# A recurrent layer with experts: the DMA program in another order, the block inverse in padded rows, two expert tiles moved

**Trace summary.** One profiled execution on the slowest core, in us unless ns is written; L12 is line 12 of the kernel. 1 busy time (PEld: TensorE's weight loads), 2 busy tenths in 40 slices (PEclk: granted clock), 3 DMA queues, 4 the chain that ended last, 5 costly groups with the idle time before them and its releaser, 6 DMA issues.

```text
span 418.0 us, 10713 instructions; the slowest of 8 cores (405.8 to 418.0 us)
## 1 busy us (share of the span) xinstructions
PE 327.3 (78%) x3926; PEld 275.3 (66%) x3926; DVE 230.0 (55%) x676; ACT 226.2 (54%) x750; POOL 142.9 (34%) x178
## 2 busy tenths in 40 slices
PE   7358759579669458978969698888988996898874
PEld 7346548468457346766858587676877886787763
DVE  2779764365597525479937275995634631233321
ACT  2226744354444415786666577675765554556331
POOL 3211736265245405424334344614144101012131
PEclk9555987898896959997989799999889999999998
DMA  6204758385661745234055706145031334000011
GB/s 196 83 1 39 204 99 143 119 172 82 160 143 72 129 113 123 66 90 124 5 81 88 133 18 130 39 98 101 4 93 45 67 52 77 3 16 15 15 37 39
DMA packets 68756, 34.62 MB, mean 83 GB/s; under 512 B 45528, under 2 KB 62560, under 8 KB 68704
## 3 DMA queue, kind: packets, MB, share of 16 engines
q1 hardware_dynamic: 68128, 33.04, 37.2%
q10 hardware_dynamic: 576, 0.89, 0.7%
HBM read 27.29 MB, written 6.63 MB: 81 GB/s over the span
## 4 chain that ended last, share of the span: by engine, by line
PE 38%; DMA 17%; DVE 16%; issue 12%; ACT 7%; SPq 6%; POOL 4%; DVEq 0%; POOLq 0%; ACTq 0%
PE bank L491 5%; PE bank L702 4%; PE bank L729 4%; DMA w_z<-in_W_z 3%; DVE inv_col L1354 3%; DMA moe_comb<-comb_scratch 3%; DVE conv L1232 3%; DVE elim L1352 3%; DMA cum<-cum_rows_scratch 2%; DMA x_tok<-in_x 2%; PE bank L743 2%; PE bank L535 2%; SPq L378 2%; ACT big L1007 2%; PE bank L637 2%
## 5 line engine op out<-in xcount | busy, mean ns | idle before, releaser
L1232 DVE SCALAR_TENSOR_TENSOR conv<-bank,conv_w,conv 128x256 f32<-128x256 f32 (+3 forms) x128 | 82.3, 643 | 29.3 <-ACT conv L946 22.3
L946 ACT ACTIVATE conv<-bank,conv_w 128x512 f32<-128x512 f32 (+1 forms) x48 | 29.5, 615 | 52.9 <-PE bank L491 52.0
L491 PE MATMUL bank<-xh,w_lo 128*128 128x512 f32 (+1 forms) x96 | 45.5, 474 | 4.9 <-DVE conv L1232 4.9
L1619 POOL TENSOR_TENSOR kk<-kk,half 128x4 f32<-128x4 f32 x16 | 17.0, 1065 | 73.5 <-DVE kk L1246 73.5
L743 PE MATMUL bank<-xnT,moe_w 128*128 128x256 f32 x112 | 32.9, 446 | 8.6 <-DMA moe_w<-in_moe_w 8.6
L491 PE MATMUL bank<-xl,w_hi 128*128 128x512 f32 (+1 forms) x96 | 38.4, 400 | 0.0
L491 PE MATMUL bank<-xh,w_hi 128*128 128x512 f32 (+1 forms) x96 | 38.2, 398 | 0.0
L1639 POOL TENSOR_TENSOR rs<-rs,half 128x2 f32<-128x2 f32 x16 | 11.1, 697 | 75.8 <-DVE rs L1329 75.8
L743 PEld LDWEIGHTS bank<-xnT,moe_w 128*128 128x128 f32 x112 | 24.6, 227 | 14.1 <-DMA moe_w<-in_moe_w 9.9
L1573 POOL TENSOR_TENSOR w_lo<-w_raw,w_hi 128x768 fp32r<-128x768 f32 x16 | 29.2, 1824 | 12.8 <-ACT w_hi L935 12.8
L535 PE MATMUL bank<-big 128*128 128x128 f32 (+1 forms) x128 | 28.2, 346 | 5.5 <-DVE big L1270 5.5
(11 more groups left out here) (189 smaller groups left out, 855.4 us busy)
## 6 DMA issues: line engine op xcount, KB each, us to landing
w_raw<-in_W_heads SPq DMA_DIRECT2D x14, 384.0 KB, 5.9
moe_w<-in_moe_w SPq DMA_DIRECT2D x14, 384.0 KB, 6.4
decay<-eg_rows_scratch SPq DMA_DIRECT2D x16, 256.0 KB, 4.9
masked_scratch<-big SPq DMA_DIRECT2D x16, 256.0 KB, 4.4
cum<-cum_rows_scratch SPq DMA_DIRECT2D x16, 128.0 KB, 6.6
w_z<-in_W_z SPq DMA_DIRECT2D x16, 128.0 KB, 3.9
w_out<-in_W_out SPq DMA_DIRECT2D x16, 128.0 KB, 2.6
inv_t<-inv_t_scratch SPq DMA_DIRECT2D x16, 64.0 KB, 2.5
```

The lines of the kernel that those rows point to most:

```text
L491: last = nc.tensor.matmul(PJ[m % 2][:, 0:WIN - n0], x[:, a % NSPLIT, col:col + P], y[:, k, n0:WIN], start=(i == 0), stop=(i == len(parts) ...
L946: nc.scalar.activation(ACC[:, ACC_AT[j]:ACC_AT[j] + n], PJ[m % 2][:, skip:skip + n], ACT.Copy, scale=scale).then_inc(S["t0"], 1)
L1232: nc.vector.scalar_tensor_tensor(out=acc, in0=src, scalar=w, in1=acc, op0=ALU.mult, op1=ALU.add).then_inc(S[name], 1)
L1619: nc.gpsimd.tensor_tensor(kk[:, unit(a2)], kk[:, unit(a2)], half[:, 0, :], ALU.pow).then_inc(S["kp"], 1)
```

**Starting point.**

| what | value |
|---|---|
| time, median of 3 (range) | 421.25 us (418.01 to 421.32) |
| profiled execution | 419.89 us; span of its slowest core 418.0 us, of all cores 405.8 to 418.0 |
| busy on that core | TensorE 327.3, VectorE 230.0, ScalarE 226.2, GpSimd 142.9 us |
| granted TensorE clock | 0.51 of full from 30 to 40 us, 0.76 from 60 to 80, 0.79 from 120 to 160, 0.92 from 160 to 200 |
| VectorE busy from 120 to 160 us | 21.89 of 40 us |
| x loaded, first chain piece | 2.11 us, for 8.21 us |
| TensorE idle for z weights (line 702) | 4.3 us |
| writes of inverse blocks | 8 of 64 KB each by column and 8 by row, median 4.2 and 3.0 us to landing |

**Task.**

```python
xn = layernorm(x)                                  # x: 4 x 512 x 256
mixed = silu(causal_conv4(xn @ W_qkv))             # 16 heads, q, k, v of 128
q, k = l2norm(q) * 128 ** -0.5, l2norm(k)
beta = sigmoid(xn @ W_b); g = -exp(A_log) * softplus(xn @ W_a + dt_bias)
for t in tokens:                                   # per head, state S is 128 x 128
    S = S * exp(g[t])
    delta = (v[t] - k[t] @ S) * beta[t]
    S = S + outer(k[t], delta); o[t] = q[t] @ S
o = o * silu(xn @ W_z)
s = (o * rsqrt(mean(o * o) + eps) * norm_weight) @ W_out
comb = top2 of softmax(xn @ gate_w), 8 experts     # hidden 176 each, shared hidden 352
ffn = sum_e comb[e] * (silu(xn @ w_gate[e]) * (xn @ w_up[e])) @ w_down[e] + shared expert
out = x + s * silu(ffn)
```

**Change tried.** SyncE's list is reordered: in step t the decays of head t+1 are issued (before: t+2), then the Gram block reads, the inverse read-backs, expert weights of the tiles that begin in step t+1, z weights, head weights, routing rows; last in the step stand the inverse blocks' writes and the masked Gram matrix. The decay and cumulative rows have semaphores of their own. The inverse is spread on VectorE into rows of 32 padded with zeros (tiles `XPT` and `XPI`, 128 x 16 x 32; a 0/1 column per partition parity chooses the half) and written in one contiguous transfer each, so the zero fill of the scratch at the start is gone. The first merge (`merge(mg, 1)`) moves from slot 5 to slot 3, ahead of the value transposes, which now wait for all its evictions; the query transposes lose their wait. x is loaded by SyncE and ScalarE in turn. Expert tiles 0 to 11 begin one step earlier (two a step from step 1 on), tiles 12 and 13 take steps 7 and 8, one each; routing rows are written in step 0. Some small tiles share memory, identity constants are built in step 3, and a fourth buffer holds routing rows.

```diff
@@ -56,7 +56,8 @@
 ELIM_AT = {}
-COMB_STEP = 1
+COMB_STEP = 0
+ONES_STEP = 3
 SLOTS = 6
@@ -81,8 +82,8 @@
     for m in range(NHT):
-        t = 2 + m // 2
-        if m % 2 == 0:
+        t = 1 + m // 2 if m < 12 else m - 5
+        if m % 2 == 0 or m > 11:
             at = {"up": (t, 0), "gate": (t, 1), "hidden": (t, 2), "weigh": (t, 3), "down": (t, 4)}
@@ -126,7 +127,7 @@
-NRAW, NSPLIT, NMOE, NCBB, NOG, NT64, NTD, NWZ, NE_, AHEAD = 3, 2, 4, 3, 4, 3, 3, 4, 3, 1
+NRAW, NSPLIT, NMOE, NCBB, NOG, NT64, NTD, NWZ, NE_, AHEAD = 3, 2, 4, 4, 4, 3, 3, 4, 3, 1
 WARM = 24
@@ -205,6 +206,7 @@
+    combT, zer, ones64, D64 = OG[0:NE, 2], OG[0:NH * NCH, 3, 0:P], OG[0:NH * NCH, 3, P:2 * P], DP[0:NH * NCH, 0, 0:NH * NCH]
     SG, H, CBB = YT, OG, sb("moe_comb", [P, NCBB, OWN])
@@ -309,6 +311,10 @@
         return C_AT_STEP.get(t + 2)
+
+    def tiles_up(t):
+
+        return sorted(m for (u, s), m in TICK_AT["up"].items() if u == t)
@@ -341,7 +347,7 @@
                 sp.dma_start(CUM[:, a % NE_], D["cum_rows"].rearrange("r t -> (r t)")
-                             [a * WIN + PRE * P:(a + 1) * WIN].partition_broadcast(P)).then_inc(S["eb"][a % NE_], 16)
+                             [a * WIN + PRE * P:(a + 1) * WIN].partition_broadcast(P)).then_inc(S["qc"][a % NE_], 16)
@@ -373,55 +379,60 @@
                         sp.wait_ge(S["td"][i], 32 * len(range(i, GH * (g - 1), NTD)))
-                for name, x in (("inv_t", XT), ("inv", XI)):
-                    for v in range(2):
-                        sp.dma_start(bass.AP(tensor=D[name].tensor, offset=(g % 2) * GH * NCH * P * BL + v * SB * (BL + 1),
-                                             ap=[[BL * BL, P // 2], [BL, SB], [1, SB]]), x[v:P:2]).then_inc(S["xd"], 16)
+                for name, x in (("inv_t", XPT), ("inv", XPI)):
+                    sp.dma_start(D[name][g % 2].rearrange("h c (q j) i -> (h c q) (j i)", j=SB),
+                                 x[:].rearrange("p j i -> p (j i)")).then_inc(S["xd"], 16)
...
                 g, h = divmod(n, GH)
-                sp.wait_ge(S["xd"], 64 * (g + 1))
+                sp.wait_ge(S["xd"], 32 * (g + 1))
                 if n >= NTD:
...
-            for c in range(NCH):
+            for c in range(0, NCH, 2):
                 sp.dma_start(X[:, c, :], D["x"][P * c:P * c + P, :]).then_inc(S["x"][c], 16)
...
             load(2)
-            sp.wait_ge(S["zt"], 1)
-            for name in ("inv_t", "inv"):
-                sp.dma_start(D[name].rearrange("b h c p i -> (b h c p i)").rearrange("(p n) -> p n", p=P),
-                             BIG[:, RING - 1, 0:2 * GH * NCH * BL]).then_inc(S["zd"], 16)
...
             decays(0)
-            decays(1)
             back = 0
...
                 up, p, p1, f, f1, yq, yh = heads_of_c(t)
-                mg = head_of_m(t)
-                if t < NMOE:
-                    load_experts(t)
-                if live(A_AT_STEP.get(t + 2)):
-                    decays(A_AT_STEP[t + 2])
-                if t == COMB_STEP:
-                    sp.wait_ge(S["cc"], 1)
-                    sp.dma_start(D["comb"], combT[:]).then_inc(S["cd"], 16)
-                    comb_rows(0)
-                    comb_rows(1)
+                if live(a0):
+                    decays(a0)
+                if live(A_AT_STEP.get(t - 2)):
+                    blocks_in(A_AT_STEP[t - 2])
+                while back in M_STEP and M_STEP[back] <= t + AHEAD and back // GH in [ELIM_DONE[d] for d in ELIM_DONE if d[0] < t]:
+                    blocks_back(back)
+                    back += 1
+                for m in tiles_up(t + 1):
+                    if m % 2 == 0:
+                        load_experts(m)
                 for gate in gates_at(t + 1):
...
                         sp.dma_start(WZ[:, gate % NWZ], D["W_z"][gate]).then_inc(S["wz"][gate % NWZ], 16)
+                if live(a0) and a0 + NRAW - 1 < NH:
+                    load(a0 + NRAW - 1)
+                for m in tiles_up(t + 1):
+                    if m % 2:
+                        load_experts(m)
+                if t == COMB_STEP:
+                    sp.wait_ge(S["cc"], 1)
+                    sp.dma_start(D["comb"], combT[:]).then_inc(S["cd"], 16)
+                for m in tiles_up(t + 1):
+                    if m < NEXP_T:
+                        comb_rows(m)
                 if live(yq):
@@ -430,27 +441,14 @@
                     sp.dma_start(XO, D["x"][WIN - OWN:WIN].rearrange("(c p) d -> p c d", p=P)).then_inc(S["gx"], 16)
-                while back in M_STEP and M_STEP[back] <= t + AHEAD and back // GH in [ELIM_DONE[d] for d in ELIM_DONE if d[0] < t]:
+                for d in ELIM_DONE:
+                    if d[0] == t:
+                        blocks_out(ELIM_DONE[d])
+                if live(a2):
+                    masked_out(a2)
+                if t in [d[0] for d in ELIM_DONE]:
                     blocks_back(back)
                     back += 1
-                if live(a2) and a2 % GH:
-                    blocks_in(a2 - 1)
-                for s in range(SLOTS):
-                    if s == 3 and live(a2):
-                        masked_out(a2)
-                        if a2 % GH == GH - 1:
-                            blocks_in(a2)
-                    m, done = TICK_AT["up"].get((t, s)), TICK_AT["down"].get((t, s))
-                    if live(m) and m + 2 < NEXP_T:
-                        comb_rows(m + 2)
-                    if live(done) and done + NMOE < NHT:
-                        load_experts(done + NMOE)
-                    if (t, s) in ELIM_DONE:
-                        blocks_out(ELIM_DONE[t, s])
-                        blocks_back(back)
-                        back += 1
-                if live(a0) and a0 + NRAW - 1 < NH:
-                    load(a0 + NRAW - 1)
             sp.wait_ge(S["res"], 1)
@@ -503,12 +501,10 @@
-            def turn_q(a, t):
+            def turn_q(a):
                 pe.wait_ge(S["si"], 3 * a + 2)
...
                     pe.wait_ge(S["ve"], a)
-                if merged(t):
-                    pe.wait_ge(S["me"], 6 * merged(t))
                 for c in range(OCH):
@@ -517,7 +513,7 @@
                 if live(mg):
-                    pe.wait_ge(S["mr"], mg + 1)
+                    pe.wait_ge(S["me"], 6 * mg + 6)
                 for c in range(NCH):
@@ -555,8 +551,6 @@
                     pe.wait_ge(S["mr"], n + 1)
-                    if live(a2):
-                        pe.wait_ge(S["ve"], a2 + 1)
                     for c in range(NCH):
@@ -825,8 +819,8 @@
                     level(up, 1, None)
-                if live(a2):
-                    turn_v(a2, mg)
+                if live(mg):
+                    merge(mg, 1)
                 tick(t, 3)
@@ -835,28 +829,28 @@
                     grams(a2, (3,))
+                if live(a2):
+                    turn_v(a2, mg)
                 if live(yh):
                     turn_y(yh, f, up, 0)
-                if t == COMB_STEP:
-
-                    pe.wait_ge(S["cb"], 1)
-                    for c in range(OCH):
-                        last = nc.tensor.transpose(B_p[0:NE, chunk(c)], CB[:, c, :], ident[:])
-                    last.then_inc(S["ct"], 1)
                 tick(t, 4)
...
                     level(up, 2, yh)
-                if live(mg):
-                    merge(mg, 1, a2, None)
                 if live(a0):
...
                     level(up, 3, None)
+                if t == COMB_STEP:
+
+                    pe.wait_ge(S["cb"], 1)
+                    for c in range(OCH):
+                        last = nc.tensor.transpose(B_p[0:NE, chunk(c)], CB[:, c, :], ident[:])
+                    last.then_inc(S["ct"], 1)
                 tick(t, 5)
@@ -1075,6 +1069,8 @@
+            for c in range(1, NCH, 2):
+                act.dma_start(X[:, c, :], D["x"][P * c:P * c + P, :]).then_inc(S["x"][c], 16)
             for a in range(2):
@@ -1146,19 +1142,18 @@
                     level(up, 1)
+                if live(mg):
+                    merge(mg)
                 tick(t, 3)
...
                     delta_f(f1, 1)
+                if live(a2):
+                    values(a2)
                 if live(yh):
                     y_columns(yh)
-                if live(a2):
-                    values(a2)
                 if live(a1):
                     silu(a1, QRY)
-                if t == COMB_STEP:
-                    act.wait_ge(S["ct"], 1)
-                    nc.scalar.activation(combT[:], B_p[0:NE, 0:OWN], ACT.Copy).then_inc(S["cc"], 1)
                 tick(t, 4)
@@ -1169,8 +1164,9 @@
                     level(up, 3)
-                if live(mg):
-                    merge(mg)
+                if t == COMB_STEP:
+                    act.wait_ge(S["ct"], 1)
+                    nc.scalar.activation(combT[:], B_p[0:NE, 0:OWN], ACT.Copy).then_inc(S["cc"], 1)
                 tick(t, 5)
@@ -1342,7 +1338,7 @@
                     if g:
-                        dve.wait_ge(S["xd"], 64 * g)
```

(53 more changed lines are left out.)

**Predicted.** TensorE, walking its program in order, was taken to stop because SyncE's one in-order queue is late. Savings of 10, 10, 3, 2 and 3 make 28, less 4 for VectorE: 24 us, from 421.25 to 397 us, range 386 to 408.

**Effect.** The edit saved 6.5% of the run time.

The kernel takes 393.9 us (median of 4, 390.12 to 395.57) where the kernel before took 421.28 us beside it; the ratio is 0.9348, 95% interval 0.9243 to 0.9453. In a second set, with 421.01 us for the kernel before, it took 389.77 us, ratio 0.928 (0.9139 to 0.9422). The profiled execution took 395.57 us; the span of its slowest core is 393.7 us. In some executions of any of these kernels one die runs at a lower clock and the time is longer; each ratio and its interval are taken from undisturbed executions alone, so that a ratio need not be the quotient of the two medians.

The account below looks back on a forecast made before the run.

Parts of the forecast that it names:

- TensorE's wait for inverse blocks: At the merge: the inverse leaves at about 130 and is back by 137, before TensorE's merge at 140; saves 10 us.
- its waits for expert weights and routing rows: TensorE's idle time for these loads, 14.5 us in sum, shrinks; 4 given back as step 1 takes two tiles; saves 10 us.
- clock (TensorE's busy time): The slower clock around these idles, 0.79 of full from 120 to 160 us, returns about 3 us.
- start of step 1: At the start, x on two queues without the zero fill beside it saves 2 us; identity copies save nothing.
- waits for merge evictions and z weights: Later waits, 11.7 us (query transposes) and 4.3 us; merge ends earlier, but value transposes inherit its wait; saves 3 us.
- waits for VectorE: VectorE, busy 21.89 of 40 us in a chain with TensorE, will set some steps instead; 4 us taken off.
- expert work only moves: Expert tiles on TensorE: the work itself moves between steps and costs the same there.

**Why the prediction was right, and where its terms were off.**

The forecast was 397 us from 421.25, with a range of 386 to 408; the kernel took 393.9 us (ratio to before 0.9348), 27.4 us less against a forecast of 24.

**The main cause** is the wait at the head of SyncE's list. Before, each step's list began with the decay load of head t+2, whose buffer comes free only when GpSimd has scaled the queries of that same step; SyncE stood 112.0 us on it, and expert weights, routing rows and inverse blocks stood behind. With this one load put one step later in the otherwise unchanged kernel, the time was 387.8 us beside 421.0 us, ratio 0.9277; the whole change, on the same chip, gave 0.928. With SyncE's old list put back into the changed kernel it was 410.9 us beside 416.4, ratio 0.9887. So the blocked head is the main cause: to free it is enough for the whole gain, within 1.4%, and with the old list as a whole all but 1.1% is lost. The one entry by itself was not put back into the changed kernel.

The total was nearer than its terms. The table sets each term of the forecast beside what the profiles show, for the slowest core of each kernel, from which the forecast was made, and for the mean of the eight cores (us saved; the rows overlap in part and do not add up to the span).

| term | forecast | slowest core | mean of eight |
|---|---|---|---|
| TensorE's wait for inverse blocks | 10 | 10.9 | 12.4 |
| its waits for expert weights and routing rows | 10 | 9.1 | 3.9 |
| clock (TensorE's busy time) | 3 | 4.5 | 10.9 |
| start of step 1 | 2 | 5.3 | 4.7 |
| waits for merge evictions and z weights | 3 | 4.4 | 4.2 |
| waits for VectorE | -4 | -8.3 | -2.7 |
| span | 24 | 24.3 | 28.3 |

**Inverse blocks, forecast 10 us.** Right. Before, their write left 9.9 us after VectorE had them, and TensorE stood 10.32 us at the first merge and 13.2 us in all; after, the write left at once, the first merge waited 0.34 us, and 2.3 us are left in all. The padded rows, written in one piece each, had no part in the time that could be measured: with the scattered writes kept and only the decay load moved, the first merge waited 0.34 us as well, and the sum was 3.8 us.

**Weights and routing rows, forecast 14.5 less 4 given back in step 1.** Right on the core it was read from: the waits fell from 14.5 us to 5.4 us, and these 5.4 stand in step 1, where the first tile is up before its weights have landed. It was too large for the others: by the mean of the eight cores they fell from 10.5 us to 6.6. That expert work only moves is borne out as far as can be seen: with the tiles at their old places the ratio was 0.935, against 0.9348 and 0.928.

**The clock, forecast 3 us.** Right in kind, and too small. TensorE was busy 327.3 us before and 322.8 after with the same 3926 matmuls, but the slowest core of the kernel after had the lowest granted clock of its eight, 0.903. By the mean of the eight cores the busy time fell from 325.6 to 314.7 us, while the granted clock rose from 0.901 to 0.928; a second execution of the changed kernel gave 313.8 us. From 120 to 160 us the slowest core was granted 0.87 of full in place of 0.79. So more than a third of the gain, 10.9 of 28.3 us by that mean, is TensorE doing the same work in less time. That the higher clock is what shortens it is read from the rows; no run here holds the clock fixed.

**The start, forecast 2 us.** Mis-sized: by the mean of the eight cores step 1 begins at 33.6 us in place of 38.3, so it is 4.7 us (5.3 on the slowest core). I had reckoned the load of x alone; with all x issued from one queue and still no zero fill, step 1 began at 37.8 us, so issuing x from two engines gives 4.2 us of it. With two, x is also ahead of the head weights on ScalarE's queue: the fourth chunk's statistics begin at 5.97 us in place of 8.26 on the slowest cores (5.4 in place of 9.1 by the mean), and the first head weights are split at 8.84 us in place of 5.02. The Trainium skill (DMA: Bandwidth & Descriptors, section Issuing engines are not separate DMA queues) says that transfers issued from several engines interleave on the same DMA engines and that only issue time is saved. The trace bears out the sharing, by the weights that come later. It differs on the saving: issuing takes 1.78 us for four loads and 0.85 us for two, which is less than x gained, so the order against the weights probably did the rest. That share was not tested by itself.

**The waits for merge evictions and z weights, forecast 3 us.** The first gave nothing: 11.7 us before the query transposes became 11.6 us before the value transposes. The wait moved from one to the other. The z weights, those of the output gate, gave their 4.3 us, of which nothing is left. Steps 9 to 15 are 6.9 us shorter in all; what the rest of that was is not separated.

**VectorE taking over, 4 us taken off.** Right in kind, but not where it was looked for. On the slowest core the Gram matmuls' wait for VectorE rose from 5.5 to 13.8 us; by the mean of the eight cores it rose from 8.9 to 11.6, and to 9.6 in a second execution. On the slowest core 9.8 us of it is one idle in step 5, in which VectorE itself stood 8.54 us for blocks from DRAM: the store of the masked matrix, issued at 84.84 us behind three loads of weights and the routing rows, took 9.8 us to land, and the read issued at 94.66 us came in just before 101.55. That those transfers held it up is read from the trace. The early tiles are not needed for it: with the tiles at their old places the waits for VectorE were 13.0 us by the mean. With only the decay load moved they were 6.3 us, and with the whole new list in the kernel before 8.5, so neither a faster pipeline nor the new list brings them by itself; which other part does stays open.

That the total came within 4 us is in part luck: by the mean of the eight cores the clock gave 8 us and the start 3 us more than forecast, and weights and routing rows 6 us less. What I did not see is that one entry of the list held the whole gain: I shared it out over the change's parts.

**What to carry to other kernels.**

In a DMA list that runs in order, look first at what its first entry of each step waits for: a refill with buffers to spare can be issued one step later and set free everything behind it. Ask of each entry whether its wait was over before the list came to it; one that waits for the present step belongs at the end. When a change has many parts, try the smallest edit that removes the longest wait by itself: here it was worth all of it, 33 us, and the rest of the change together (padding, second queue for x, new merge slot, moved tiles, the other entries' order) added nothing to it that could be measured.

**What the runs showed of the hardware that was not expected.**

Under the new order most of the large loads take longer to land, with the same bytes (34.62 MB in all). The median from issue to landing, page of the kernel after:

```profile
w_raw<-in_W_heads SPq DMA_DIRECT2D x14, 384.0 KB, 8.5
moe_w<-in_moe_w SPq DMA_DIRECT2D x14, 384.0 KB, 8.3
decay<-eg_rows_scratch SPq DMA_DIRECT2D x16, 256.0 KB, 7.1
```

Before, these were 5.9, 6.4 and 4.9 us. This core shows more of it than most. By the mean of the eight cores' medians the head weights went from 5.5 us to 7.1, the expert weights from 6.1 to 7.6, the decay rows from 4.5 to 5.9 and the reads of Gram blocks, 32 KB each, from 4.1 to 5.6; in a second execution of the changed kernel they were 6.2, 7.5, 5.0 and 4.8. The store of the masked matrix went the other way, from 4.4 us to 2.7. That the loads now lie closer together is a likely reason, which no run tests.

Written padded, 256 KB in one contiguous transfer, the inverse took 2.1 us by column and 2.6 by row to landing (medians of the slowest core), where before 64 KB in scattered rows took 4.2 and 3.0. Part of that is the order too: with only the decay load moved the scattered writes took 2.8 and 3.0 us, and with the old list the padded ones took 3.7 and 4.4.
